# One 256 KB load moved from the SyncE queue to the ScalarE queue in a two-layer graph network

## The chip, the cores and the metric

The kernel runs on all eight cores of one Trainium2 chip. Each core works on one graph of the batch and the cores do not talk to each other. The metric is the device time of the slowest core in microseconds (us). A profile shows, for one execution, the instructions of each engine: PE (TensorE; PEld is its weight load), DVE (VectorE), ACT (ScalarE), POOL (GpSimd) and SP (SyncE). SP computes nothing here; it issues DMA transfers.

## The reference, cut to what matters

Per graph, `x` is 1024 x 256, `adj` is 1024 x 1024, `W` is 256 x 512, all in 32-bit floats.

```python
deg = jnp.sum(adj, axis=-1, keepdims=True)
agg = jnp.einsum('bij,bjf->bif', adj, x) / jnp.maximum(deg, EPS)
out = jnp.einsum('bnf,of->bno', jnp.concatenate([x, agg], axis=2), W)
x = _layernorm(x + relu(out))                       # layer 0
Ah = A + eye;  dh = rsqrt(sum(Ah, -1));  An = dh * Ah * dh
out = jnp.einsum('bnm,bmf,fc->bnc', An, X, kernel) + bias
x = _layernorm(x + relu(out))                       # layer 1
```

## The kernel before

To keep the precision of 32 bits, every operand of a matrix product is split into a rounded part (`hi`) and what is left (`lo`), and each product is made of three: hi by hi, hi by lo, lo by hi. The split costs elementwise work: ACT or DVE rounds a tile that has been loaded (`copy`, line 226, or a DVE copy), and DVE subtracts (`minus`, line 347).

The first stage computes Y = x W for eight tiles t of 128 rows. The 256 features that are summed over are two halves, f = 0 and f = 1; half f needs `w_raw[:, f]`, a tile of 128 x 512 (256 KB) that `load_w(f)` loads. The transposed x comes in six loads (`XT_GROUPS`): tiles 0 to 3 one by one (128 KB each), then 4 and 5, then 6 and 7. Each load has a semaphore of its own (`w_loaded`, `xt_loaded`).

PE first runs 18 products on a constant tile (`keep_busy`). Then `first_products` works on tiles 0 and 1 together: six products of 512 columns with f = 0, and after that six with f = 1, which wait for `w2_hi_done` and `w1_hi_done` to reach 2, that is for both column halves of `w_hi[:, 1]`. Tiles 2 to 7 follow with six products each, and each waits for its `xt_lo`. Next come `aggregate(t)` (adj by Y, eight times 24 products), the gathering products of the second layer, and its projections. PE runs the same list of products to the end.

Each engine works through its list in the written order, so the order around the change is that of the code. SP issues `load_w(0)`, `load_xt(0)`, `load_xt(1)`, `load_w(1)`, `load_xt(2)` to `load_xt(5)`, and then the eight adjacency tiles with the x rows between them. ACT loads its function table (line 293) and then does `round_w2(0)`, `round_xt(1)`, `round_w2(1)`, `round_xt(2)` and so on, each as soon as its load's semaphore is full. DVE does the following, again in order:

```python
round_w1(0)
dve.wait_ge(xt_loaded[0], 16)
nc.vector.tensor_copy(xt_hi[:, 0], xt_raw[:, 0]).then_inc(xt_hi_dve, 1)
dve.wait_ge(xt_hi_dve, 1)
lower_xt(0)
lower_w(0)
dve.wait_ge(xt_hi_act, 1)
lower_xt(1)
round_w1(1)
lower_w(1)
```

Of the kernel before, what the change touches and what calls it, by code (L numbers as in the profile page):

```python
# [28 lines left out]
def gnn_two_layers(nc, adjT, x, xT_first, xT_pairs, w, k, bias, out, out_last):  # L29
# [7 lines left out]
    with ctx:  # L37
        def sb(name, shape, dt=F32, align=32):
            return ctx.enter_context(nc.sbuf_tensor(name, shape, dt, align_bytes=align))

        def sem(name):
            return ctx.enter_context(nc.semaphore(name))
# [13 lines left out]
        w_raw = sb("w_raw", [P, FT, 2 * F])  # L56
# [43 lines left out]
        w_loaded = [sem(f"w_loaded{f}") for f in range(FT)]  # L100
# [36 lines left out]
        def cols(t):  # L137
            return slice(t * P, (t + 1) * P)
# [19 lines left out]
        @block.sync  # L158
        def _(sp):
            def load_xt(g):  # L160
                t0, t1 = XT_GROUPS[g]
                source = xT_first[g] if g < SINGLE else xT_pairs[g - SINGLE]
                sp.dma_start(xt_raw[:, t0:t1], source).then_inc(xt_loaded[g], 16)  # L163

            def load_adj(t):
                sp.dma_start(raw[:, t], adjT[t]).then_inc(adj_loaded[t], 16)

            def load_x(h):
                sp.dma_start(x_sb[:, h * TH:(h + 1) * TH], x[h]).then_inc(x_loaded[h], 16)

            def load_w(f):
                sp.dma_start(w_raw[:, f], w[f]).then_inc(w_loaded[f], 16)  # L172

            load_w(0)
            load_xt(0)
            load_xt(1)
            load_w(1)
            for g in range(2, len(XT_GROUPS)):
                load_xt(g)
            for t in range(TH):  # L180
                load_adj(t)
            load_x(0)
            for t in range(TH, T):
                load_adj(t)
            load_x(1)
            sp.dma_start(k_raw[:], k).then_inc(k_loaded, 16)
            sp.dma_start(bias_sb[:], bias).then_inc(bias_loaded, 16)
            for t in range(T):
                sp.wait_ge(diag_done, t + 1)
                sp.wait_ge(agg_done, t + 1)  # L190
                sp.dma_start(a_hi[:, t, cols(t)].bitcast(F32),
                             diag_hi[:, t].bitcast(F32)).then_inc(diag_placed[t], 16)
                sp.dma_start(a_lo[:, t, cols(t)].bitcast(F32),
                             diag_lo[:, t].bitcast(F32)).then_inc(diag_placed[t], 16)
            for q in range(T // 2 - 1):

                sp.wait_ge(out_ready, 2 * q + 2)
                sp.dma_start(out[q], x1[:, 2 * q:2 * q + 2]).then_inc(out_stored, 16)

            for scaled, t in ((last_scaled_dve, T - 1), (last_scaled_act, T - 2)):  # L200
                sp.wait_ge(scaled, 1)
                sp.dma_start(out_last[t - (T - 2)], x1[:, t]).then_inc(out_stored, 16)
            sp.wait_ge(out_stored, 16 * (T // 2 + 1))
# [20 lines left out]
        def _(act):  # L224
# [62 lines left out]
            def norm1(q):  # L287
                act.wait_ge(nb1_done, q + 1)
                for t in (2 * q, 2 * q + 1):
                    nc.scalar.activation(x1[:, t], x1[:, t], ACT.Identity, scale=rstd1[:, t:t + 1],  # L290
                                         bias=nb1[:, t:t + 1]).then_inc(out_ready, 1)

            nc.scalar.preload_act_table(ACT.Abs_reciprocal_sqrt)
            def round_w2(f):
                act.wait_ge(w_loaded[f], 16)
                copy(w_hi[:, f, 0:F], w_raw[:, f, 0:F]).then_inc(w2_hi_done, 1)
# [492 lines left out]
```

## Time and profile before

| | before |
|---|---|
| device time, median of 3 runs (lowest to highest) | 77.34 us (77.1 to 77.44) |
| the profiled execution: its device time | 77.57 us |
| the profiled execution: span of its slowest core (core 3) | 75.7 us |
| spans of the eight cores | 74.1 to 75.7 us |
| PE busy in the span of core 3 | 67.8 us (90%) |
| DVE, ACT, POOL busy | 53.3 us, 34.6 us, 16.8 us |
| DMA | 9.37 MB, mean 124 GB/s |

The span runs from the first to the last instruction of a core; the device time holds 1.87 us more, around the span. Busy PE time is the time in which at least one product is under way. A product that has been issued overlaps the next one, so the spacing of the starts says more about PE's pace than the length of one product. A row of the timeline gives the start, the length, the engine, the line, the operation, and in brackets how long the engine had been idle before it and what ended that.

### The profile page before, as it was taken

To read this page: it belongs to the slowest core of one execution; us is meant where nothing else is said; L and a number is where in the kernel's file an instruction comes from. 1 tells how busy PE (TensorE), PEld (TensorE's weight loads), DVE (VectorE), ACT (ScalarE), POOL (GpSimd) and SP (SyncE) were. 2 spreads that over 40 slices of the span, in tenths; PEclk is the share of its full clock that TensorE was granted. 3 is DMA by queue.
4 is the path that set the end of the run, shared out by engine and by line. 5 is a ranking of instruction groups with operands and counts; after the bars stand their busy time and mean duration, and the time that the engine had idled before them with its cause. 6 is when DMAs were issued, how large, how long until landed. Compare 5 with 4: busy or idle time off the path is not lost.

```text
span 75.7 us, 1297 instructions; the slowest of 8 cores (74.1 to 75.7 us)
## 1 busy us (share of the span) xinstructions
PE 67.8 (90%) x452; PEld 62.9 (83%) x452; DVE 53.3 (70%) x164; ACT 34.6 (46%) x75; POOL 16.8 (22%) x31
## 2 busy tenths in 40 slices
PE   3999499999999999999999999999999999999000
PEld 3996388888999999999999888878999999999000
DVE  1081578399799999998992998901559973595950
ACT  6040577998975542702817215004101192717750
POOL 3000005769999998000000000000000000000000
PEclk9999999999999999999999999999999999999955
DMA  0957999999999832202202200000000003030303
GB/s 2 264 90 184 322 331 325 342 320 359 312 331 369 310 98 67 69 6 75 69 3 69 64 5 0 0 0 0 0 9 0 4 16 122 0 139 0 139 0 139
DMA packets 5909, 9.37 MB, mean 124 GB/s; under 512 B 656, under 2 KB 3600, under 8 KB 5904
## 3 DMA queue, kind: packets, MB, share of 16 engines
q1 hardware_dynamic: 5904, 9.31, 38.7%
q8 instruction: 3, 0.05, 0.3%
q14 instruction: 2, 0.02, 0.1%
HBM read 7.21 MB, written 1.05 MB: 109 GB/s over the span
## 4 chain that ended last, share of the span: by engine, by line
PE 81%; DMA 8%; DVE 3%; SPq 2%; ACT 1%; issue 1%; DVEq 0%; ACTq 0%
PE banks L613 81%; DMA w_raw<-w 8%; DVE x L453 1%; SPq L163 1%; ACT x L341 1%; DVE stats L463 1%; ACT w_hi L226 1%; SPq L172 0%; DVE rs_corr L510 0%; DVE moments L467 0%; DVE rs_value L473 0%; DVE rstd L514 0%; DVE shift L500 0%; DVE x L503 0%; DVEq L508 0%
## 5 line engine op out<-in xcount | busy, mean ns | idle before, releaser
L613 PE MATMUL banks<-y_hi,adj_hi 128*128 128x258 f32 x64 | 18.1, 283 | 0.0
L613 PE MATMUL banks<-y_hi,adj_lo 128*128 128x258 f32 x64 | 18.0, 281 | 0.0
L613 PE MATMUL banks<-y_lo,adj_hi 128*128 128x256 f32 x64 | 18.0, 281 | 0.0
L613 PE MATMUL banks<-adj_hi,x1s_hi 128*128 128x256 f32 (+1 forms) x48 | 15.3, 319 | 0.0
L613 PE MATMUL banks<-adj_hi,x1s_lo 128*128 128x256 f32 (+1 forms) x48 | 15.3, 319 | 0.0
L613 PE MATMUL banks<-adj_lo,x1s_hi 128*128 128x256 f32 (+1 forms) x48 | 15.3, 319 | 0.0
L613 PEld LDWEIGHTS banks<-y_lo,adj_hi 128*128 128x128 f32 x64 | 12.1, 189 | 0.0
L613 PEld LDWEIGHTS banks<-y_hi,adj_hi 128*128 128x128 f32 x64 | 12.1, 189 | 0.0
L613 PEld LDWEIGHTS banks<-y_hi,adj_lo 128*128 128x128 f32 x64 | 12.1, 189 | 0.0
L347 DVE TENSOR_TENSOR adj_lo<-adj_raw,adj_hi 128x1024 fp32r<-128x1024 f32 x8 | 10.6, 1341 | 1.0 <-ACT adj_hi L226 1.0
L613 PEld LDWEIGHTS banks<-adj_lo,x1s_hi 128*128 128x128 f32 x48 | 9.0, 188 | 0.7
L613 PEld LDWEIGHTS banks<-adj_hi,x1s_hi 128*128 128x128 f32 x48 | 9.0, 188 | 0.7
L613 PEld LDWEIGHTS banks<-adj_hi,x1s_lo 128*128 128x128 f32 x48 | 9.0, 188 | 0.7
L226 ACT ACTIVATE adj_hi<-adj_raw 128x1024 fp32r<-128x1024 f32 x8 | 8.4, 1070 | 1.5 <-DMA adj_raw<-adjT 1.5
L216 POOL TENSOR_TENSOR adj_diag<-adj_raw,ident 128x128 f32<-128x128 f32 x8 | 6.2, 773 | 11.5 <-DMA adj_raw<-adjT 11.5
L613 PE MATMUL banks<-w_hi,xt_hi 128*128 128x512 f32 x16 | 6.8, 426 | 1.1 <-ACT w_hi L226 1.1
L613 PE MATMUL banks<-w_hi,xt_lo 128*128 128x512 f32 x16 | 6.5, 405 | 0.0
L613 PE MATMUL banks<-w_lo,xt_hi 128*128 128x512 f32 x16 | 6.5, 414 | 0.0
L253 ACT ACTIVATE x<-x,neg_mean_rstd,rs_inverse 128x256 f32<-128x256 f32 x7 | 3.9, 596 | 5.6 <-DVE neg_mean_rstd L412 5.6
L220 POOL TENSOR_TENSOR adj_diag_lo<-adj_diag,adj_diag_hi 128x128 fp32r<-128x128 f32 x8 | 5.9, 734 | 0.6
L347 DVE TENSOR_TENSOR gath_lo<-banks,gath_hi 128x256 fp32r<-128x256 f32 (+1 forms) x6 | 3.0, 510 | 4.1 <-ACT gath_hi L226 3.9
L226 ACT ACTIVATE gath_hi<-banks 128x256 fp32r<-128x256 f32 (+1 forms) x6 | 2.6, 449 | 6.8 <-PE banks L613 6.7
(75 smaller groups left out, 114.3 us busy)
## 6 DMA issues: line engine op xcount, KB each, us to landing
adj_raw<-adjT SPq DMA_DIRECT2D x8, 512.0 KB, 11.5
x_sb<-x SPq DMA_DIRECT2D x2, 512.0 KB, 14.1
out<-x SPq DMA_DIRECT2D x3, 256.0 KB, 2.0
w_raw<-w SPq DMA_DIRECT2D x2, 256.0 KB, 4.7
xt_raw<-xT_first SPq DMA_DIRECT2D x4, 128.0 KB, 4.6
xt_raw<-xT_pairs SPq DMA_DIRECT2D x2, 256.0 KB, 6.4
adj_hi<-adj_diag_hi SPq DMA_DIRECT2D x8, 64.0 KB, 1.8
adj_lo<-adj_diag_lo SPq DMA_DIRECT2D x8, 64.0 KB, 1.9
```

Source lines behind the costliest of these rows:

```text
L163: sp.dma_start(xt_raw[:, t0:t1], source).then_inc(xt_loaded[g], 16)
L216: nc.gpsimd.tensor_tensor(diag[:, t], raw[:, t, t], ident[:], ALU.add).then_inc(diag_sum, 1)
L220: nc.gpsimd.tensor_tensor(diag_lo[:, t], diag[:, t], diag_hi[:, t].bitcast(F32), ALU.subtract).then_inc(diag_done, 1)
L226: return nc.scalar.activation(o, i, ACT.Copy)
L253: nc.scalar.activation(x1[:, t], x1[:, t], ACT.Identity, scale=inv[:, t, 1:2], bias=nb[:, t:t + 1]).then_inc(x1_done, 1)
L341: nc.scalar.activation(x1[:, T - 2], x1[:, T - 2], ACT.Copy, scale=rstd1[:, T - 2:T - 1]).then_inc(last_scaled_act, 1)
L347: return nc.vector.tensor_tensor(o, a, hi.bitcast(F32), ALU.subtract)
L453: nc.vector.scalar_tensor_tensor(x1[:, t], proj1_bank(t), inv[:, t, 0:1], x1[:, t], ALU.mult, ALU.max).then_inc(resid1_done, 1)
L463: nc.vector.bn_stats(stats1[:, t], x1[:, t]).then_inc(stats1_done, 1)
L613: return nc.tensor.matmul(o, stationary, moving, start=start, stop=stop)
```

## The change

`load_w(1)` goes out of SP's list. ACT issues the same transfer, into the same tile and with the same semaphore, as its first instruction, ahead of the table load. SP issues everything else in the order it had.

```diff
             load_w(0)
             load_xt(0)
             load_xt(1)
-            load_w(1)
             for g in range(2, len(XT_GROUPS)):
                 load_xt(g)
...
+            act.dma_start(w_raw[:, 1], w[1]).then_inc(w_loaded[1], 16)
             nc.scalar.preload_act_table(ACT.Abs_reciprocal_sqrt)
```

SP at the start of its program before; `w_raw` is the tile of W, `xt_raw` that of the transposed x, `adj_raw` that of the adjacency:

```order
L158 UNCONDITIONAL_BRANCH
L172 DMA w_raw<-w 128x512
L163 DMA xt_raw<-xT_first 128x256 x2
L172 DMA w_raw<-w 128x512
L163 DMA xt_raw<-xT_first 128x256 x2
L163 DMA xt_raw<-xT_pairs 128x512 x2
L166 DMA adj_raw<-adjT 128x1024 x4
```

And SP at the same place in the changed kernel:

```order
L158 UNCONDITIONAL_BRANCH
L172 DMA w_raw<-w 128x512
L163 DMA xt_raw<-xT_first 128x256 x4
L163 DMA xt_raw<-xT_pairs 128x512 x2
L166 DMA adj_raw<-adjT 128x1024 x4
```

The second load of W is gone from between the second and the third load of x, and all that stood behind it moves up by one.

ACT at the start of its program before; `w_hi` and `xt_hi` are the rounded parts:

```order
L223 UNCONDITIONAL_BRANCH [waits barrier_Pool_Activation_PE_DVE_SP_release]
L293 ACT_TABLE_LOAD
L226 ACTIVATE w_hi<-w_raw 128x256 [waits w_loaded0]
L226 ACTIVATE xt_hi<-xt_raw 128x256 [waits xt_loaded1]
L226 ACTIVATE w_hi<-w_raw 128x256 [waits w_loaded1]
L226 ACTIVATE xt_hi<-xt_raw 128x256 [waits xt_loaded2]
```

And ACT in the changed kernel:

```order
L222 UNCONDITIONAL_BRANCH [waits barrier_Pool_Activation_PE_DVE_SP_release]
L292 DMA w_raw<-w 128x512
L293 ACT_TABLE_LOAD
L225 ACTIVATE w_hi<-w_raw 128x256 [waits w_loaded0]
L225 ACTIVATE xt_hi<-xt_raw 128x256 [waits xt_loaded1]
L225 ACTIVATE w_hi<-w_raw 128x256 [waits w_loaded1]
L225 ACTIVATE xt_hi<-xt_raw 128x256 [waits xt_loaded2]
```

ACT has one instruction more, the load, ahead of the table load; the order of its other work and what each step waits for stay. The lists of PE, DVE and POOL are the same in both kernels.

## Rows read from the trace of the kernel before

**Rows 1.** Chain that ended last, core 3: start us, us, what.

```profile
2.10 6.18 DMA w_raw<-w
...
8.78 61.20 PE banks L613 x427
```

**Rows 2.** Spans of cores and their mean granted clock.

```profile
core 1: 75.2 us, clock 0.979
...
core 3: 75.7 us, clock 0.976
...
core 7: 75.4 us, clock 0.977
```

**Rows 3.** Timeline of core 3, SP's first issues: start us, us, what.

```profile
0.74 0.37 SPq L172 DMA_DIRECT2D w_raw<-w  x1
...
1.17 0.90 SPq L163 DMA_DIRECT2D xt_raw<-xT_first  x2
...
2.10 0.43 SPq L172 DMA_DIRECT2D w_raw<-w  x1
2.58 0.90 SPq L163 DMA_DIRECT2D xt_raw<-xT_first  x2
```

**Rows 4.** Stretches of core 3: busy us of engines, PEclk, DMA share, GB/s.

```profile
2.50:3.50 1.00, 1.00 (x7) 1.00 (x7) 0.00 (x0) 0.00 (x0) 0.00 (x0) 1.00 0.98 357
...
4.00:4.50 0.50, 0.50 (x4) 0.50 (x4) 0.45 (x2) 0.42 (x1) 0.00 (x0) 1.00 0.11 33
4.50:7.00 2.50, 2.50 (x10) 2.08 (x9) 1.41 (x4) 0.42 (x1) 0.00 (x0) 1.00 0.79 149
...
7.50:8.50 1.00, 0.17 (x1) 0.00 (x0) 0.19 (x1) 0.19 (x1) 0.00 (x0) 1.00 1.00 346
```

**Rows 5.** Timeline of core 3, ACT and DVE.

```profile
0.74 1.28 ACT L293 ACT_TABLE_LOAD   x1 [0.74 <-PEq L777]
...
4.05 0.42 ACT L226 ACTIVATE w_hi<-w_raw 128x256 fp32r<-128x256 f32 x1 [2.03 <-DMA w_raw<-w]
...
4.26 0.29 DVE L525 CAST xt_hi<-xt_raw 128x256 fp32r<-128x256 f32 x1
...
4.58 0.43 DVE L347 TENSOR_TENSOR xt_lo<-xt_raw,xt_hi 128x256 fp32r<-128x256 f32 x1
4.92 0.42 ACT L226 ACTIVATE xt_hi<-xt_raw 128x256 fp32r<-128x256 f32 x1 [0.45 <-DMA xt_raw<-xT_first]
4.92 0.68 DVE L347 TENSOR_TENSOR w_lo<-w_raw,w_hi 128x512 fp32r<-128x512 f32 x1
...
8.64 0.74 ACT L226 ACTIVATE xt_hi<-xt_raw 128x256 fp32r<-128x256 f32 x2
...
14.84 1.31 DVE L347 TENSOR_TENSOR adj_lo<-adj_raw,adj_hi 128x1024 fp32r<-128x1024 f32 x1 [0.52 <-ACT adj_hi L226]
```

**Rows 6.** Timeline of core 3, PE's products of the first stage.

```profile
5.20 0.63 PE L613 MATMUL banks<-w_hi,xt_hi 128*128 128x512 f32 x1
5.62 0.63 PE L613 MATMUL banks<-w_hi,xt_lo 128*128 128x512 f32 x1
...
7.28 0.40 PE L613 MATMUL banks<-w_hi,xt_lo 128*128 128x512 f32 x1
8.78 0.50 PE L613 MATMUL banks<-w_hi,xt_hi 128*128 128x512 f32 x1 [1.10 <-ACT w_hi L226]
...
9.81 0.62 PE L613 MATMUL banks<-w_lo,xt_hi 128*128 128x512 f32 x2
10.27 0.39 PE L613 MATMUL banks<-w_hi,xt_hi 128*128 128x512 f32 x1
...
18.43 0.28 PE L613 MATMUL banks<-y_hi,adj_hi 128*128 128x258 f32 x1
```

**Rows 7.** Timelines of core 7 and then core 1, second half's first product.

```profile
8.22 0.50 PE L613 MATMUL banks<-w_hi,xt_hi 128*128 128x512 f32 x1 [0.63 <-ACT w_hi L226]
...
8.31 0.50 PE L613 MATMUL banks<-w_hi,xt_hi 128*128 128x512 f32 x1 [0.62 <-ACT w_hi L226]
```

## The prediction

> **What bounds the kernel now.** I read the chain of waits first. On core 3, the slowest, it holds two long pieces: the load of `w_raw` that SP issues at 2.10, 6.18 us long, and behind it PE's products, 61.20 us without a break [rows 1]. So from 8.78 on nothing is waited for until the last products, and a microsecond won before 8.78 is won at the end, as long as no operand comes late afterwards. Next I read what stands around that load. PE has done the six products of the first half of W by 7.28 + 0.40 = 7.68 and then idles for 1.10 us until ACT has rounded the second half [rows 6]. Third, the spans of the cores, because the slowest decides: core 3 has 75.7 us, core 7 has 75.4, core 1 has 75.2 [rows 2]. On those two the same gap is 0.63 and 0.62 us, and the second half begins at 8.22 and at 8.31 [rows 7]. Last I read how fast the transfers go. From 2.5 to 3.5 core 3 gets 357 GB/s, from 4.0 to 4.5 only 33, from 4.5 to 7.0 some 149, and from 7.5 on 346 again [rows 4]. The early loads are thus not held back by their bytes alone: for three microseconds after the first 512 KB (the first half of W and two tiles of x) the transfers run at less than half their pace, and the second half of W is the load behind those.
>
> **The change part by part.**
>
> *The load of the second half starts earlier.* SP begins to issue it at 2.10, its first load at 0.74 [rows 3]. ACT is free at 0.74, when it begins its table load [rows 5], so the issue moves up by 2.10 - 0.74 = 1.36 us and no longer stands behind the two tiles of x.
>
> *ACT's own time.* An issue on SP takes 0.37 to 0.43 us [rows 3]. The trace has none on ACT. Its price lies between nothing and what ACT has free: the table load would end at 0.74 + 0.43 + 1.28 = 2.45 where it now ends at 2.02, and ACT then idles for 2.03 us before its first rounding at 4.05 [rows 5]. I take 0.43 us, from the nearest row, wholly hidden by that idle time. Without that cover it would cost the 0.43.
>
> *SP's later loads.* All that SP issues behind the removed load moves up by 2.58 - 2.10 = 0.48 us [rows 3]. That concerns tiles 2 to 7 of x, the adjacency and the rest. It costs nothing, and helps tile 2.
>
> *The first half of W loses its lead.* This is the price of the change. Now 256 KB more are under way before tile 0 of x. If both halves share the transfers evenly, all that PE needs first comes later by the time of 256 KB: at 357 GB/s that is 0.262 MB / 357 GB/s = 0.73 us, at 149 GB/s it is 1.76 us [rows 4]. If the first half still goes ahead, it is nothing. I take 0.73, since the first loads ran at 357. Then, on core 3: the first half lands at 4.05 + 0.73 = 4.78 and is rounded by ACT until 5.20; tile 0, rounded by DVE at 4.26 now, is rounded at 4.99 to 5.28 [rows 5]. PE's first product stands at 5.20 now, behind its 18 constant products [rows 6], so it begins at about 5.3: of the 0.73 us only 0.1 reach PE. The low part of tile 0 takes 0.43 and the low part of W 0.68 [rows 5], until 5.3 + 0.3 + 0.7 = 6.35 with their overlap; PE wants the last at about 6.2 and loses 0.1 to 0.2 more. Tile 1 lands at 4.92 + 0.73 = 5.65, is rounded until 6.07, and DVE has its low part at 6.35 + 0.42 = 6.8. PE ends the six products of the first half at about 7.85 rather than 7.68.
>
> The Trainium skill speaks against a gain here: "DMA: Bandwidth & Descriptors", section "Queues, rings and completion order", says that every transfer engine takes turns, packet by packet, between the queues that have work, and its section "Issuing engines are not separate DMA queues" says that a second issuing engine saves issue time only. By that rule the two halves of W land together, and the sum above (0.73 us late for all that comes first) is the right one; if the queues were served in order of issue the 0.73 would fall away, and by the row of PE's first product only some 0.2 us of it. What the rule does not allow for in this case is the row of 33 GB/s: there the transfer engines stand idle at a share of 0.11.
>
> *The second half is there in time.* 768 KB have to come before it and tile 1 are whole, where it was 512 KB for tile 1 alone: no later than 5.65 by the same sum. DVE rounds its columns after the low part of tile 1, at 6.8 to 7.1, ACT its own at 6.07 to 6.5. Both are before 7.85. The gap of 1.10 us closes, and the second half's products begin at 7.85 rather than 8.78: **0.93 us on core 3**.
>
> *What is late next.* After six products of 0.23 us (two take 10.27 - 9.81 = 0.46 [rows 6]) PE wants tile 2 at 7.85 + 1.4 = 9.25. ACT has tile 2 and tile 3 by 8.64 now, without having waited for them there [rows 5]. The bytes ahead of tile 2 are the same as before and its issue is 0.48 earlier: by 8.64 - 0.48 = 8.16 at the latest, with 0.42 for rounding and 0.43 for the low part it is ready at 9.0. So it is just in time, and with no gain at all in the transfers 0.25 us late. The adjacency is further off: the low part of its first tile ends at 14.84 + 1.31 = 16.15, and PE needs it at 18.43 now [rows 5, 6], at 17.5 then.
>
> *The sum over the cores.* If the second half's products begin at 7.85 everywhere, core 1 gains 8.31 - 7.85 = 0.46 and core 7 gains 8.22 - 7.85 = 0.37 [rows 7]. The spans become 75.7 - 0.93 = 74.8, 75.2 - 0.46 = 74.7 and 75.4 - 0.37 = 75.0 [rows 2]. The slowest core goes from 75.7 to 75.0: **0.7 us**. The profiled execution took 77.57 us, so 76.9; it stands 0.23 above the median of the runs, 77.34. The forecast for the median is 77.34 - 0.7 = **76.6 us**.
>
> A second queue may cost something around the span (1.87 us now, 77.57 - 75.7). No row shows it; I bound it by nothing on the one side and by one more issue, 0.43, on the other, and take nothing, since a queue that is already open by then costs only its issue.
>
> **The rivals.**
>
> *The gap closes fully.* If the weak stretch from 4.0 to 7.0 goes with the standing in line, all gaps of the three cores close: 1.10, 0.63 and 0.62 [rows 6, 7]. The spans would be 74.6, 74.8 and 74.6, the slowest 0.9 us shorter, and with a good draw of the cores 1.3: 76.4 to 76.0 us. For it speaks the low share of 0.11 in the weakest half microsecond; against it that the stretch behind it has a share of 0.79 at 149 GB/s [rows 4], so the engines are occupied there with something.
>
> *The transfer was not the limit.* PE then waits for tile 2 instead, which comes no sooner than now. The end moves by what lies between the second half and tile 2 today, on core 1 some 0.2 to 0.3 us and on others nothing: 77.0 to 77.3 us, no measurable change. That tile 2 and tile 3 are rounded right behind the second half at 8.64 [rows 5] speaks for it. The same time comes out if ACT's issue were so slow that the load starts no earlier than now.
>
> *Slower: PE starts so late that it keeps the lower clock.* The first products run 5.62 - 5.20 = 0.42 us apart, which for 512 columns is the 1.2 GHz level, and the later ones 0.23 apart, the 2.4 GHz level [rows 6], while the column of the granted clock shows 1.00 [rows 4]. PE has been busy with constant products since before 2.5 and still the pace rises only near 7.3 on core 3. If the first half comes 1.76 us late (149 GB/s), tile 0 is rounded at 6.3 and PE idles for 0.95 us behind its constant products. If that gap puts off the rise, the twelve products of tiles 0 and 1 all run 0.42 apart: 6.35 + 12 x 0.42 = 11.4 against 10.27 today [rows 6], 1.1 us slower, 78.5 us. With the rise where it is now it would be 6.35 + 2 x 0.42 + 10 x 0.23 = 9.5, a gain. It decides from the point where the twelve products no longer end by 10.27. The Trainium skill, "TensorE: Matmul & The Clock Gate", section "Part 1: The HAM clock gate", says the array starts at half its clock, goes to the full one after it has been kept busy and falls back after idling; the trace agrees with the first two by the spacings above, and cores 7 and 1 kept their pace over gaps of 0.6 us.
>
> **How the numbers follow.** The forecast with its own scatter (76.3 to 77.0) gets 0.47, the full closing 0.20, no change 0.20, slower by the clock or by the first half's delay 0.13. The range is 75.8 to 77.7: down from the full closing by the 0.2 us by which the runs shown scatter, and up past no change, so that most of the slower case and the far tail of the gain, under 0.2 together, are left out. A measurement of this kernel can tell 0.5%, 0.39 us, from no change: faster is below 76.95. Of the forecast 0.43 lies there and of the full closing all 0.20, so faster has 0.63; same has 0.04 from the forecast and 0.20, which is 0.24; slower has 0.13.
>
> **What would show each step.** In the changed profile: ACT's issue at about 0.74 with the table load behind it, over by 2.5; the first half's roundings at 4.5 to 4.9 rather than 4.05; PE's first product at 5.2 to 5.5; no wait of PE before the second half's products, which begin at 7.6 to 8.0; tile 2's low part by 9.0; the first aggregating product of core 3 at 17.3 to 17.7 rather than 18.43. In the chain, the load of W is replaced by the constant products or by a tile of x. The prediction is wrong if the first half lands after 5.8, if products stay 0.42 apart beyond 8, or if tile 2 is rounded as late as 8.6.

## The result and the profile after

The change makes the kernel slower. The median is 79.2 us (six runs, 78.51 to 80.36) against 77.39 us for the kernel before beside it (six runs, 77.1 to 77.9); the ratio is 1.018, with an interval of 1.013 to 1.024. Runs in which one die is longer at a lower clock than the other, the profiled one (79.17 us, cores 4 to 7) among them, are left out of this and of every later ratio, so a ratio can differ from that of two medians. The readings below are from core 3, on the die of cores 0 to 3 (median clock 0.989), from core 5, the shortest, and from core 7, the slowest.

Spans and granted clocks of cores after the change:

```profile
core 0: 74.7 us, clock 0.992
core 1: 76.4 us, clock 0.988
core 2: 75.0 us, clock 0.984
core 3: 76.7 us, clock 0.989
...
core 5: 74.2 us, clock 0.980
...
core 7: 77.3 us, clock 0.974
```

Core 1 had 75.2 and core 3 had 75.7 us before [rows 2]; both are about a microsecond longer, while core 5 has the shortest span of all. The kernel now comes in two kinds of cores, short ones (74.2 to 75.0 us) and long ones (76.4 to 77.3). Here is the chain of core 3 (start us, us, what), where [rows 1] had the load of `w_raw`:

```profile
0.74 0.37 SPq L172
1.16 5.09 DMA xt_raw<-xT_first
...
6.71 64.23 PE banks L613 x433
```

Tile 0 of x, issued at 1.16 right behind the first half of W, now ends the wait, and PE's unbroken work starts at 6.71 and takes 64.23 us. Before, it started at 8.78 and took 61.20 [rows 1]. The stretch that PE had already done before 8.78 has become part of the unbroken one. The timeline of the same core shows what came late (start us, us, engine, line, operation, idle time before it):

```profile
0.73 0.40 ACTq L292 DMA_DIRECT2D w_raw<-w  x1
...
1.17 1.28 ACT L293 ACT_TABLE_LOAD   x1 [1.17 <-PEq L777]
...
5.79 0.42 ACT L225 ACTIVATE w_hi<-w_raw 128x256 fp32r<-128x256 f32 x1 [3.34 <-DMA w_raw<-w]
...
6.27 0.29 DVE L525 CAST xt_hi<-xt_raw 128x256 fp32r<-128x256 f32 x1 [0.19 <-DMA xt_raw<-xT_first]
...
6.71 0.77 PE L613 MATMUL banks<-w_hi,xt_hi 128*128 128x512 f32 x1 [1.32 <-DVE xt_hi L525]
...
9.56 0.63 PE L613 MATMUL banks<-w_hi,xt_hi 128*128 128x512 f32 x1
...
11.23 0.40 PE L613 MATMUL banks<-w_hi,xt_hi 128*128 128x512 f32 x1
...
19.40 0.28 PE L613 MATMUL banks<-y_hi,adj_hi 128*128 128x258 f32 x1
```

The first half of W lands at 5.79, 1.74 us later than the 4.05 of [rows 5]. Tile 0 is rounded at 6.27 rather than 4.26. PE idles 1.32 us behind its constant products and begins at 6.71 rather than 5.20. The products of the second half (from 9.56) wait for nothing, as was intended: the gap of 1.10 us in [rows 6] is gone. But they begin later than the 8.78 of before, and the first aggregating product stands at 19.40 against 18.43 [rows 6], which is the whole loss of this core. From 6.71 to 9.56 there are six products, 0.48 us apart on average; in the kernel before the pace had risen by 7.3. Summed up to the first product of tile 2 (11.23 now, 10.27 before): PE starts 1.51 us later, saves the gap of 1.10, and needs 0.55 more for the same twelve products, 0.96 in all.

On core 7, the slowest, the pace costs more. PE idles 1.62 us, its products have come to 0.27 apart by 8.45 (0.23 is the full pace), and then they fall back to 0.43 while the granted clock goes to 0.50. The rows of stretches give the length in us, the busy us of PE, weight load, DVE, ACT and POOL, then granted clock, DMA share and GB/s:

```profile
6.87 0.47 PE L613 MATMUL banks<-w_hi,xt_hi 128*128 128x512 f32 x1 [1.62 <-DVE xt_hi L525]
```

```profile
7.00:8.00 1.00, 0.89 (x3) 0.37 (x4) 1.00 (x3) 0.96 (x3) 0.00 (x0) 1.00 1.13 273
...
9.00:10.00 1.00, 1.00 (x4) 0.81 (x3) 1.00 (x4) 0.51 (x1) 0.00 (x0) 0.50 1.04 301
```

Its first aggregating product stands at 20.02, where it stood at 17.85 before.

The transfers of core 3 and of core 5, in the same kind of rows (the first three are core 3, the others core 5):

```profile
1.50:2.50 1.00, 1.00 (x6) 1.00 (x6) 0.00 (x0) 0.95 (x1) 0.02 (x1) 1.00 0.00 0
2.50:3.50 1.00, 1.00 (x7) 1.00 (x7) 0.00 (x0) 0.00 (x0) 0.00 (x0) 1.00 0.97 125
...
4.50:5.50 1.00, 0.90 (x5) 0.60 (x3) 0.00 (x0) 0.00 (x0) 0.00 (x0) 1.00 1.12 366
```

```profile
2.50:3.50 1.00, 1.00 (x7) 1.00 (x7) 0.00 (x0) 0.00 (x0) 0.00 (x0) 1.00 1.00 350
...
4.50:5.50 1.00, 1.00 (x6) 0.89 (x5) 0.82 (x3) 0.00 (x0) 0.00 (x0) 1.00 0.86 125
```

On core 5 the transfers run at 350 GB/s (335 before), and the weak stretch (125 GB/s) comes from 4.5 on. By the rates of the three microseconds ahead of it (143, 350 and 299 GB/s) it stands behind some 790 KB, which is about the 512 KB of before and the 256 KB that were added. Its first half lands at 4.03. On core 3 nothing has moved by 2.5 and the rate from 2.5 to 3.5 is 125 GB/s, where it was 357 [rows 4]. The first half lands at 4.0 to 4.3 on cores 0, 2 and 5 and at 5.4 to 5.9 on the other five, and those five are the long ones. Core by core that is 0.4 to 2.1 us later than before.

### The profile page after: what moved, and what is told of

It reads as the page before. It is cut to its first block, busy times and chain, and to the rows that moved or that the text cites. A ratio compares the mean times of both kernels' runs of the same rounds, so it can differ in the third digit from the quotient of the medians.

```text
span 77.3 us, 1297 instructions; the slowest of 8 cores (74.2 to 77.3 us)
## 1 busy us (share of the span) xinstructions
PE 68.7 (89%) x452; PEld 63.4 (82%) x452; DVE 52.8 (68%) x164; ACT 34.5 (45%) x75; POOL 17.5 (23%) x31
## 4 chain that ended last, share of the span: by engine, by line
PE 82%; DMA 7%; DVE 4%; issue 1%; ACT 1%; SPq 0%; DVEq 0%; ACTq 0%
PE banks L613 82%; DMA xt_raw<-xT_first 7%; DVE x L453 1%; DVE w_lo L347 1%; ACT x L341 1%; DVE stats L463 1%; SPq L172 0%; DVE rs_corr L510 0%; DVE xt_hi L525 0%; DVE moments L467 0%; DVE rs_value L473 0%; DVE rstd L514 0%; DVE shift L500 0%; DVE xt_lo L347 0%; DVE x L503 0%
## 5 line engine op out<-in xcount | busy, mean ns | idle before, releaser
L215 POOL TENSOR_TENSOR adj_diag<-adj_raw,ident 128x128 f32<-128x128 f32 x8 | 5.7, 718 | 11.1 <-DMA adj_raw<-adjT 11.1
L613 PE MATMUL banks<-w_hi,xt_lo 128*128 128x512 f32 x16 | 7.1, 442 | 0.0
L219 POOL TENSOR_TENSOR adj_diag_lo<-adj_diag,adj_diag_hi 128x128 fp32r<-128x128 f32 x8 | 6.6, 823 | 0.6
```

The lines of the kernel that those rows point to most:

```text
L215: nc.gpsimd.tensor_tensor(diag[:, t], raw[:, t, t], ident[:], ALU.add).then_inc(diag_sum, 1)
L219: nc.gpsimd.tensor_tensor(diag_lo[:, t], diag[:, t], diag_hi[:, t].bitcast(F32), ALU.subtract).then_inc(diag_done, 1)
L613: return nc.tensor.matmul(o, stationary, moving, start=start, stop=stop)
```

## The experiments

All times are medians in us, the ratio is to the kernel before on the same chip.

**A tiny load on ACT's queue.** The kernel before, with 8 KB more from the second queue:

```diff
+            act.dma_start(spare[:], bias[:, 0:16]).then_inc(spare_loaded, 16)
             nc.scalar.preload_act_table(ACT.Abs_reciprocal_sqrt)
```

> The kernel before, with one more load that nobody needs: ACT first issues 128 rows of 64 bytes (8 KB) into a spare tile from its own queue; SP's list is unchanged. It has the second queue and 128 more packets, but hardly any bytes. Theory A (bytes): no change, 77.0 to 77.7, the first half of W lands at 3.4 to 4.1. Theory B (the second queue, or its packets, disturbs): the first half lands up to 1.5 us later on some cores and the time rises to 78 to 79.5.

Measured: 77.55, ratio 1.001 (0.998 to 1.005). A second queue as such, and 128 more packets in it, cost nothing here.

**128 KB and 256 KB that nobody waits for.** The kernel before, with the load of the bias (128 KB) or of k (256 KB) moved to ACT's first place; the edit for k:

```diff
-            sp.dma_start(k_raw[:], k).then_inc(k_loaded, 16)
...
+            act.dma_start(k_raw[:], k).then_inc(k_loaded, 16)
             nc.scalar.preload_act_table(ACT.Abs_reciprocal_sqrt)
```

> The kernel before, but ACT first issues the bias load (128 KB, needed late) from its own queue; SP loses it at the end of its list. Half the bytes of the run with k. Theory A (loss by bytes put ahead of the first half, tile 0 and the second half): the first half lands about 0.4 later than before, at 3.8 to 4.5, PE still starts near 5.2 to 5.6, the second half is 0.4 to 0.8 later and the time is 77.6 to 78.8, between the runs with 8 KB (77.5) and 256 KB (79.8). Theory C (any early use of the second queue beyond some size costs the whole amount): 79.3 to 80.

> The kernel before, but ACT first issues the load of k (256 KB, needed only after 40 us) from its own queue, and SP's list keeps both halves of W and loses only k at its end. So 256 KB stand beside the first half as in the changed kernel, and the second half of W gains nothing. Theory A: the first half and tile 0 are late as in the changed kernel (tile 0 rounded at 4.5 to 6.4 by core), the second half of W is later than before too, by 0.7 to 1.8 us, and the time is 78.5 to 80, at or above the changed kernel. Theory D (the loss comes from work that the early second half of W triggers on DVE and ACT): no loss, 77 to 77.7.

Measured: with 128 KB 77.51, ratio 1.002 (0.998 to 1.006); with 256 KB 79.83, ratio 1.034 (1.026 to 1.041). So the loss does not need what an early second half of W sets off on DVE or ACT: 256 KB that go beside the first half are enough. It isn't in proportion to the bytes: half of them are covered, and the expected 77.6 or more did not show. Core 1 of the run with k, a long one:

```profile
0.74 0.40 ACTq L292 DMA_DIRECT2D k_raw<-k  x1
...
5.60 0.42 ACT L225 ACTIVATE w_hi<-w_raw 128x256 fp32r<-128x256 f32 x1 [3.15 <-DMA w_raw<-w]
6.55 0.29 DVE L525 CAST xt_hi<-xt_raw 128x256 fp32r<-128x256 f32 x1 [0.65 <-DMA xt_raw<-xT_first]
...
20.99 0.28 PE L613 MATMUL banks<-y_hi,adj_hi 128*128 128x258 f32 x1
```

The first half and tile 0 are as late as on core 3 of the changed kernel, and since the second half gained nothing, the aggregation starts still later.

**The same bytes, one queue.** SP alone, in one kernel with the second half of W put first, in another with both halves first in their own order. The edit of the second one:

```diff
             load_w(0)
+            load_w(1)
             load_xt(0)
             load_xt(1)
-            load_w(1)
```

> One queue only: SP issues the second half of W first, then the first half, then the x tiles in the old order. Theory A (what hurts is that 256 KB more go ahead of or beside the first half): the first half lands 0.7 to 1.8 us later than the 3.4 to 4.05 of the kernel before, PE's first product moves to 5.7 to 6.8, the time is 78 to 79.5. Theory B (the second queue disturbs): the first half lands at most 0.8 later, PE idles little behind its constant products, and the second half is there early, so 76.5 to 77.5.

> One queue only: SP issues both halves of W first, first half ahead, then the x tiles. The first half lands as in the kernel before (3.4 to 4.05), tile 0 of x is late by the second half's bytes. Theory A (bytes ahead): tile 0 is rounded 0.7 to 1.8 us later than 3.7 to 4.5, so PE starts at 5.5 to 6.3, idles behind its constant products on some cores and loses its pace there: 77.5 to 79. Theory B (second queue): no loss, 76.5 to 77.4.

Measured: with the second half first 80.07, ratio 1.026 (1.015 to 1.038). With the first half first, 84.03 in four runs (lowest 79.17), of which only that one could be compared, so there is no ratio. Core 2 of the first kernel:

```profile
4.52 0.42 ACT L226 ACTIVATE w_hi<-w_raw 128x256 fp32r<-128x256 f32 x1 [2.50 <-DMA w_raw<-w]
...
5.96 0.29 DVE L525 CAST xt_hi<-xt_raw 128x256 fp32r<-128x256 f32 x1 [1.15 <-DMA xt_raw<-xT_first]
...
19.50 0.28 PE L613 MATMUL banks<-y_hi,adj_hi 128*128 128x258 f32 x1
```

Here the first half is only 0.5 to 1 us late (4.4 to 5.0 over the cores), but tile 0, now behind 512 KB, is rounded at 5.1 to 6.2, and PE starts at 5.5 to 6.7, on most cores about as late as on the long ones of the changed kernel. In the second kernel the first half is in time (3.3 to 4.1), tile 0 is rounded at 5.2 to 6.1, and PE starts at 5.6 to 6.5. So it doesn't take two queues: 256 KB put ahead in one queue give the loss too.

**ACT's issue put off.** In three kernels: behind the table load, behind a small copy of ACT's own, and behind the landing of the first half. The edit of the second one against the kernel before, without the declarations of the tile and the semaphore that it adds:

```diff
-            load_w(1)
...
             nc.scalar.preload_act_table(ACT.Abs_reciprocal_sqrt)
+            act.wait_ge(eps_ready, 1)
+            copy(spare[:], eps[:]).then_inc(spare_done, 1)
+            act.wait_ge(spare_done, 1)
+            act.dma_start(w_raw[:, 1], w[1]).then_inc(w_loaded[1], 16)
```

> ACT still issues the second half of W from its own queue, but behind its table load, at about 2.05 us instead of 0.74. Theory A (the two halves of W are served side by side, so the first half loses its lead): the first half's packets are all under way before 2.05, it lands near 4.0 as in the kernel before, PE starts near 5.2, no long idle time of PE, and the time is 76.3 to 77.2 us, at or under the kernel before. Theory B (a second queue in use disturbs the first one, whenever it is opened): the first half still lands at 5.4 or later on some cores and the time stays at 78.5 to 79.5.

Measured: median 83.76 (five runs, lowest 78.72), ratio 1.020 (1.013 to 1.027). The premise was wrong: the trace has the issue at 0.77, beside the table load and not behind it. Core 0:

```profile
0.73 1.28 ACT L292 ACT_TABLE_LOAD   x1 [0.73 <-PEq L777]
...
0.77 0.39 ACTq L293 DMA_DIRECT2D w_raw<-w  x1
```

This is the changed kernel again, with the same loss; its core 0, long at 76.8 us, idles 1.59 us and has a granted clock of 0.50 from 8 to 10 us, as core 7 has above from 9 on.

> The changed kernel, but ACT waits for a one-column copy of its own before it issues the second half of W, so that the issue really falls behind the table load, at about 2.3 us, where SP issued it at 2.10 in the kernel before. The only difference left from the kernel before is that this load does not stand behind the x tiles in the same queue. Theory A (bytes that are moved ahead of the first half of W and tile 0 make these late): the first half's packets are under way from 1.8 to 3.2, so it lands at 3.4 to 4.3, tile 0 by 4.8; tile 1 is a little late; time 76.5 to 77.6. Theory C (any early use of the second queue with many bytes slows the first one): the first half lands at 5 or later on some cores, 78.5 to 79.5.

Measured: 79.42, ratio 1.030 (1.026 to 1.035). Core 2, the slowest (77.4 us):

```profile
2.26 0.38 ACTq L298 DMA_DIRECT2D w_raw<-w  x1
...
3.82 0.42 ACT L227 ACTIVATE w_hi<-w_raw 128x256 fp32r<-128x256 f32 x1 [1.59 <-DMA w_raw<-w]
4.05 0.29 DVE L530 CAST xt_hi<-xt_raw 128x256 fp32r<-128x256 f32 x1
...
8.51 0.42 ACT L227 ACTIVATE w_hi<-w_raw 128x256 fp32r<-128x256 f32 x1 [3.27 <-DMA w_raw<-w]
```

```profile
8.98 0.65 PE L618 MATMUL banks<-w_hi,xt_hi 128*128 128x512 f32 x1 [1.98 <-ACT w_hi L227]
9.43 0.63 PE L618 MATMUL banks<-w_hi,xt_lo 128*128 128x512 f32 x1
```

```profile
8.00:9.00 1.00, 0.02 (x1) 0.02 (x1) 0.34 (x2) 0.49 (x2) 0.00 (x0) 1.00 1.03 288
...
10.00:11.00 1.00, 1.00 (x4) 0.81 (x3) 0.84 (x2) 0.45 (x1) 0.00 (x0) 0.50 0.77 254
```

Both theories missed the outcome. The first half and tile 0 are in time again (3.82 and 4.05), as theory A had it, but its 76.5 to 77.6 did not come. But the second half, issued 0.16 us later than SP issued it in the kernel before, lands at 8.51: its own queue does not bring it forward. PE has idled 1.98 us when it comes, and within two microseconds the granted clock has fallen to 0.50, with products 0.45 apart.

> The changed kernel, but ACT waits for the landing of the first half of W before it issues the second half from its own queue (at 3.4 to 4.1 us). Theory A: nothing stands beside the first half and tile 0 any more, so these land as in the kernel before, PE starts near 5.2, the second half lands at 6.5 to 8.3 and the time is 77.0 to 77.8, no worse than before. Theory C: still slower than 78.

Measured: 83.88, ratio 1.090 (1.079 to 1.101). First half and tile 0 are in time, and the rest missed by far. Core 1:

```profile
3.83 0.42 ACTq L298 DMA_DIRECT2D w_raw<-w  x1
...
11.53 0.42 ACT L225 ACTIVATE w_hi<-w_raw 128x256 fp32r<-128x256 f32 x1 [5.41 <-DMA w_raw<-w]
```

It takes 7.7 us from issue to landing, in a queue that holds nothing else. By 3.83 SP has begun to issue all six loads of x, and the last of them lands at 10.19, ahead of it. Core 0 shows the order best: there ACT's load, issued at 3.29, lands at 9.53, between SP's two last loads of x, issued at 3.06 and 3.53, which land at 9.35 and 10.12. The packets that the trace records for each queue tell the same: in this kernel the first packet of ACT's load starts 2.5 to 4.2 us after its issue over the cores, when SP's queue has moved 900 to 1290 KB. In the kernel with the small copy it is 1.5 to 2.1 us, and SP's queue has moved 480 to 550 KB, about the 512 KB that SP had issued ahead. Over the kernels the landing follows the moment of issue, whichever queue it is: 0.74 lands at 4.2 to 6.1, 2.10 on SP at 6.8 to 8.3, 2.26 on ACT at 7.2 to 8.5, 3.3 to 4.1 on ACT from 9.5.

**More constant products.** The changed kernel, and as a control the kernel before, with 26 in place of 18:

```diff
-WARM = 18
+WARM = 26
```

> The changed kernel with 26 constant products ahead of the first real one instead of 18, so that PE has something to do until 5.9 to 6.9 us. The loads are as late as in the changed kernel. Theory E (much of the loss is the lower pace into which PE falls when it idles for 1.2 to 1.6 us behind the constant products): the slow cores run their first twelve products 0.23 apart sooner, and the time falls by 0.7 to 1.5 us to 77.7 to 78.5. Theory F (the loss is the late start alone, 1.3 to 1.7 us on the slow cores): 79 to 79.6, no change.

> Control for the run of the changed kernel with 26 constant products: the kernel before with 26 instead of 18. Theory E (the extra products helped there because they keep PE from idling ahead of its first real product): here the first half of W and tile 0 are in by 4.5 and PE does not idle there, so nothing is gained; the first real product moves to 6.0 to 7.0, the six products of the first half run 0.23 apart and end by 8.5, the second half comes at 7 to 8.5 as before: 77.0 to 77.9. Theory G (more constant products help any order of the loads, by raising the pace sooner): 76.0 to 76.9.

> The changed kernel with 22 constant products. Theory E (idling behind the constant products is what lowers the pace): on slow cores the idle time is 0.4 to 0.9 instead of 1.2 to 1.6 us, short of the gaps that were followed by the lower pace (1.25 and up), and fast cores start at 5.9 instead of 6.9: 77.0 to 77.8, at or a little under the run with 26. If the fall of the pace needs no such long gap: 78 to 79.

Measured: the changed kernel with 26: 77.71, ratio 1.006 (1.003 to 1.009). The kernel before with 26: 77.6, ratio 1.000 (0.997 to 1.003). The changed kernel with 22: ratio 1.002 (0.998 to 1.005), but only six of its twelve runs took 77.5 to 77.9, and four took 79.9 to 80.0 (of the kernel before beside it, four of 35 took 79.1 to 79.6), so 22 don't hold the pace reliably. Core 3 of the changed kernel with 26:

```profile
1.19 5.91 PE L613 MATMUL banks<-warm 128*128 128x256 f32 x26 [1.19 <-DVE warm L521]
5.78 0.42 ACT L225 ACTIVATE w_hi<-w_raw 128x256 fp32r<-128x256 f32 x1 [3.33 <-DMA w_raw<-w]
6.45 0.29 DVE L525 CAST xt_hi<-xt_raw 128x256 fp32r<-128x256 f32 x1 [0.38 <-DMA xt_raw<-xT_first]
...
8.88 0.39 PE L613 MATMUL banks<-w_hi,xt_hi 128*128 128x512 f32 x1
9.11 0.40 PE L613 MATMUL banks<-w_hi,xt_lo 128*128 128x512 f32 x1
...
18.42 0.28 PE L613 MATMUL banks<-y_hi,adj_hi 128*128 128x258 f32 x1
```

This core has its first half at 5.78 and tile 0 at 6.45, as late as core 3 of the changed kernel without the extra products (5.79 and 6.27). PE has no gap, its first real product stands at 6.90, from 8.20 on the products run 0.23 apart, and the aggregation starts at 18.42, as in the kernel before (18.43), not at 19.40. From the first real product to tile 2 PE needs 3.36 us here (6.90 to 10.26) and 4.52 with 18 (6.71 to 11.23). That difference of 1.16, less the 0.19 by which PE starts later here, is the 0.98 us between 18.42 and 19.40: between these two kernels, with the data equally late, the loss is pace. The control gains nothing, so the products help only where PE would idle.

How long PE idles does not settle whether the pace is lost. In the run with the issue behind the table load, core 3 idled 1.46 us and ran 0.23 apart from 8.17 on; in the run with the second half of W first, core 4 idled only 0.54 us and ran 0.43 apart until about 10; in the run with 8 KB, core 5 was back at 0.23 apart right behind a gap of 1.75 us. The gaps of "1.25 and up" in the expectation for 22 are therefore no limit, and core 6 of the changed kernel (1.16 us) was already below it. The control also confirms the first reading: there, on core 3, PE's first real product is 0.85 us later than in [rows 6] (6.05), and the time does not move, because the second half of W decides.

**A load that fits.** ACT issues tile 0 of x (128 KB) rather than W:

```diff
             load_w(0)
-            load_xt(0)
             load_xt(1)
             load_w(1)
...
+            act.dma_start(xt_raw[:, 0:1], xT_first[0]).then_inc(xt_loaded[0], 16)
             nc.scalar.preload_act_table(ACT.Abs_reciprocal_sqrt)
```

> The kernel before, but ACT issues tile 0 of x (128 KB) first from its own queue; SP issues the first half of W, tile 1, the second half of W and the rest. The first 512 KB are the same four loads' bytes in nearly the same order, and every issue behind the first moves up by 0.45. Theory H (transfers are served in the order of issue over both queues, so that what counts is which bytes are issued ahead of which): the first half lands up to 0.35 later, at 3.7 to 4.4, which PE's constant products still cover; the second half lands 0 to 0.45 earlier: 76.7 to 77.5. Theory C (a second queue with many bytes at the start hurts the first): 78.5 or more.

Measured: 76.87, ratio 0.992 (0.988 to 0.995): 0.8% faster than the kernel before. SP issues the second half at 1.64 instead of 2.10, still behind the first 512 KB. Core 2:

```profile
4.24 0.42 ACT L225 ACTIVATE w_hi<-w_raw 128x256 fp32r<-128x256 f32 x1 [1.80 <-DMA w_raw<-w]
...
6.88 0.42 ACT L225 ACTIVATE w_hi<-w_raw 128x256 fp32r<-128x256 f32 x1 [1.86 <-DMA w_raw<-w]
...
17.21 0.36 PE L613 MATMUL banks<-y_hi,adj_hi 128*128 128x258 f32 x1
```

The first half is rounded at 3.9 to 5.0 over the cores, later than the expected 3.7 to 4.4 on four of them. The constant products nearly cover that (PE idles 0.7 us at most behind them), and the second at 5.8 to 7.2 instead of 6.8 to 8.3.

## Why the prediction was wrong

- *What bounds the kernel* was right for core 3, as the control with 26 constant products shows: there PE's first real product came later and the time stayed.
- *ACT's own time* was right: issue at 0.73, 0.40 us long, table load over by 2.45, nothing waits for it.
- *The first half of W loses its lead* is the step that failed. Its mechanism was right, and its term was mis-sized: the prediction took 0.73 us, from 357 GB/s, out of bounds of nothing and 1.76. Measured on core 3 are 1.74 us, and over the cores 0.4 to 2.1. The 357 GB/s was the rate of one microsecond, from 2.5 to 3.5; after the change core 3 got 125 in it and nothing in the one before. That 1.74 lies so near the upper bound is in part luck, as the bound was worked out from 149 GB/s over the whole time.
- *Of the 0.73 us only 0.1 reach PE* fell with it. PE's own cover (constant products until 5.40) was used up by about half a microsecond of delay, so the rest, 1.3 us, reached PE as idle time. Added to it came 0.55 us of lower pace, which the forecast's sum held at nothing. (In that step 5.3 + 0.3 + 0.7 is 6.3, not 6.35; nothing hangs on it.)
- *The second half is there in time* was right on core 3: no wait of PE before its products. The 1.10 us that this saves is less than the 1.51 by which PE starts later. On core 2 PE waits 0.97 us for tile 1 instead.
- *What is late next* was right too: tile 2 is ready before PE wants it on core 3, though PE wants it only at 11.23.
- *The sum over the cores* left out two cores. Core 5 had 75.2 us before, and its second half began at 7.32 already, so a begin at 7.85 everywhere gives it nothing; core 6 (75.1 us, 7.86) is alike. By the prediction's own sum the slowest core would have gone to 75.2 at best, a gain of 0.5 and not 0.7. The rows of core 5 before:

```profile
core 5: 75.2 us, clock 0.988
```

```profile
7.32 0.50 PE L613 MATMUL banks<-w_hi,xt_hi 128*128 128x512 f32 x1
```

- *A second queue around the span* was rightly taken at nothing: 79.17 - 77.3 = 1.9 us now, 1.87 before.
- *The slower rival* is what happened, at a chance of 0.13. Its terms were close on core 3: a start at 6.35 (measured 6.71), tile 2 at 11.4 (measured 11.23, since the pace rose near 10, before all twelve products were done), 78.5 us (measured 79.2, as core 7 lost more). Its condition, a delay of 1.76 us, was a bound in the prediction's own sum; given that the load of 256 KB stood beside everything PE needs first, it deserved the larger weight. Two of the prediction's own signs of being wrong came: on core 7 the first half was rounded only from 5.93 on, and on core 3 the products stayed 0.42 apart beyond 8.
- *The rule of the skill.* "DMA: Bandwidth & Descriptors", section "Queues, rings and completion order", of the Trainium skill has each transfer engine take turns between the queues that have work. For two loads issued at the same moment the trace is in line with it: on every core of the changed kernel the two halves land within 0.6 us of each other (5.0 and 5.2 us after issue on core 3). For a load issued later, turns from the moment of issue do not fit: alone in ACT's queue it took 7.7 us and came behind SP's earlier loads. The measurement decides, and here it says order of issue. Whether the late load had reached the transfer engines while it waited, no run here shows.

What stays open is why the first half came so late on five cores of eight. On four of them (1, 3, 4 and 7) the transfers began weakly, 0 to 59 GB/s from 1.5 to 2.5 us where they had 74 to 121 before; but core 6 moved 160 GB/s in that microsecond and was as late. In the run with ACT's issue behind a small copy, three cores (2, 4 and 6) began at 25 to 55 GB/s and had the first half in time, so a weak begin alone does not do it. What the weak stretch behind the first loads is, and what decides on a core whether the pace is lost, is open as well.

## What to carry to other kernels

Before a load is moved forward, count the bytes that will then stand ahead of the first thing the busiest engine needs, and price them at the rate of the weak stretch as well as at the best one: here 1.76 us by the one and 0.73 by the other, and 1.74 was measured on core 3. A second queue saved the issue time of the first here, some 0.45 us per load, and did not let a late load overtake; what gained was a small load that had to come early anyway. When a filler keeps TensorE busy until its data arrive, size it anew whenever the arrival moves: here 26 products in place of 18 took back most of the loss (ratio 1.006 for 1.018).

## What the runs showed of the hardware

- A DMA issue that stands behind the table load in ACT's list is issued at 0.77, while the table load runs from 0.73 to 2.01.
- In the two runs in which ACT issued late, the early loads of both queues landed in the order of their issue, to within 0.3 us: a load issued on ACT at 3.29 landed at 9.53, between two of SP that were issued at 3.06 and 3.53 and landed at 9.35 and 10.12.
- PE kept the 1.2 GHz level (products 0.43 apart) until about 10 on core 3 of the changed kernel, after a gap of 1.32 us, while its granted clock reads 1.00. In the run with ACT's issue behind a small copy, core 2 had been at 0.23 apart; after a gap of 1.98 us it fell back to 0.43, and there the granted clock reads 0.50. The same loss thus shows in the profile in two ways, and only the spacing of the products shows both.
